# A five-layer graph network on one core: layer 0 as one stage with 10 dense chunks, and edge counts built between the strip units as 16-bit pairs

**Trace summary.** How to read it: one execution, slowest core, us unless ns; L and a number is a source line. 1 busy time by engine, 2 the same in 40 slices (tenths; PEclk the granted TensorE clock), 3 DMA queues, 4 the chain that set the end, 5 groups by cost and what they waited for, 6 DMA issues and landing times.

```text
span 5561.8 us, 63872 instructions
## 1 busy us (share of the span) xinstructions
PE 4745.6 (85%) x21358; PEld 3498.8 (63%) x21358; DVE 2355.7 (42%) x6086; ACT 3702.4 (67%) x3175; POOL 4023.2 (72%) x4195
## 2 busy tenths in 40 slices
PE   5566666668887999999899999989999988999997
PEld 3233333336666777777677777767777767777775
DVE  7687888852332333333333333323333332333333
ACT  3566666656665777776667777667677756777773
POOL 2577777777775777777677777767777776777776
PEclk9889888889998999999999999999999999999998
DMA  5755565566768777778777777977777787777775
GB/s 189 233 199 191 198 204 198 198 214 199 213 206 273 225 227 222 229 229 280 217 214 226 226 219 224 284 221 217 223 227 218 224 271 226 216 215 214 217 215 151
DMA packets 830906, 1222.34 MB, mean 220 GB/s; under 512 B 88449, under 2 KB 656130, under 8 KB 823954
## 3 DMA queue, kind: packets, MB, share of 16 engines
q1 hardware_dynamic: 629888, 669.78, 39.5%
q0 software_dynamic: 200288, 546.90, 31.8%
q10 hardware_dynamic: 434, 1.81, 0.1%
HBM read 1031.88 MB, written 186.25 MB: 219 GB/s over the span
## 4 chain that ended last, share of the span: by engine, by line
POOL 61%; issue 20%; PE 11%; DMA 4%; DVE 2%; ACT 1%; POOLq 1%; DVEq 0%; SPq 0%; ACTq 0%
POOL messages L826 61%; PE four_ps L1791 6%; DMA messages<-table,src_stage 3%; PE agg_ps L1681 2%; PE four_ps L1626 1%; DVE gate_r L1186 0%; PE r_ps L1697 0%; DMA raw<-adjacency 0%; PE agg_ps L1688 0%; PE z_ps L1697 0%; PE r_ps L1701 0%; PE z_ps L1701 0%; PE four_ps L1702 0%; PE r_ps L1634 0%; PE r_ps L1708 0%
## 5 line engine op out<-in xcount | busy, mean ns | idle before, releaser
L826 POOL DMA_INDIRECT messages<-table,src_stage x4151 | 3989.5, 961 | 1455.0 <-issue 1249.1
L1013 ACT ACTIVATE counts<-raw 128x2048 fp32r<-128x2048 uint8 x1624 | 2636.6, 1688 | 505.9 <-PE four_ps L1791 300.3
L1791 PE MATMUL four_ps<-counts,parts 128*128 128x512 f32 x11368 | 2794.0, 403 | 74.0 <-ACT counts L1013 58.7
L1791 PEld LDWEIGHTS four_ps<-counts,parts 128*128 128x128 f32 x11368 | 2151.9, 191 | 622.1 <-issue 164.1
L1285 DVE TENSOR_TENSOR selection<-agg_ps,dst_stage 128x1024 fp32r<-128x1024 bf16 x522 | 635.2, 1217 | 2420.6 <-PE agg_ps L1688 2417.3
L1681 PE MATMUL agg_ps<-messages,selection 128*128 128x256 f32 x4151 | 699.5, 316 | 424.8 <-DMA messages<-table,src_stage 424.3
L1681 PEld LDWEIGHTS agg_ps<-messages,selection 128*128 128x128 f32 x4151 | 593.9, 207 | 485.1 <-DMA messages<-table,src_stage 482.7
L988 ACT ACTIVATE room<-four_ps 128x784 uint8<-128x784 f32 x832 | 631.0, 821 | 343.8 <-PE four_ps L1752 341.9
L1752 PE MATMUL four_ps<-room 128*128 128x392 bf16 x1664 | 435.8, 364 | 204.7 <-ACT room L988 128.4
L1419 DVE TENSOR_SCALAR room<-room 128x392 bf16<-128x392 f16 x1664 | 443.3, 329 | 132.6 <-PE four_ps L1752 129.9
L1752 PEld LDWEIGHTS four_ps<-room 128*128 128x128 bf16 x1664 | 116.9, 102 | 494.6 <-issue 170.4
(11 more groups left out here) (175 smaller groups left out, 2468.4 us busy)
## 6 DMA issues: line engine op xcount, KB each, us to landing
raw<-adjacency SPq DMA_DIRECT2D x812, 448.0 KB, 4.2
adjacency<-room SPq DMA_DIRECT2D x52, 1568.0 KB, 6.1
messages<-table,src_stage POOLq DMA_INDIRECT x4151
parts<-table SPq DMA_DIRECT2D x35, 1792.0 KB, 13.4
table<-table_stage SPq DMA_DIRECT2D x108, 512.0 KB, 5.8
h_old<-states SPq DMA_DIRECT2D x120, 256.0 KB, 5.1
states<-h_new SPq DMA_DIRECT2D x108, 256.0 KB, 4.7
table<-room SPq DMA_DIRECT2D x12, 512.0 KB, 3.0
```

The lines of the kernel that those rows point to most:

```text
L826: nc.gpsimd.indirect_dma_start(messages[:, slot, t, :, :].rearrange("p i f -> p (i f)").bitcast(F32), None, table[k.layer % 2], bass.Indir ...
L1013: nc.scalar.activation(to, of, ACT.Copy).then_inc(expanded, 1)
L1791: last = mm(strip_ps, parts[:, block, half, :], counts[:, p % 2, at, :], start=(p == 0 and at == 0 and half == 0), stop=(p == PIECES - 1 a ...
```

**Starting point.**

| | us |
|---|---|
| median of 3 runs | 5568.71 |
| range of the runs | 5567.23 to 5568.88 |
| the profiled execution, its own time | 5563.56 |
| its span in the trace | 5561.8 |
| TensorE matmul busy | 4745.6 (85%) |
| GpSimd busy | 4023.2 (72%) |
| ScalarE busy | 3702.4 (67%) |
| VectorE busy | 2355.7 (42%) |

**Computes.**

```python
h = jnp.maximum(_layernorm(x, axis=-1), 0.0)
h = jnp.maximum(h @ enc_w1.T + enc_b1, 0.0) @ enc_w2.T + enc_b2
def step(h, w):                      # for each of the 5 conv_w
    m = h @ w
    agg = jax.ops.segment_sum(m[src], dst, num_segments=n_nodes)
    gi = agg @ gru_wih.T + gru_bih
    gh = h @ gru_whh.T + gru_bhh
    ...                              # r, z = sigmoid, n = tanh(i_n + r * h_n)
    return (1.0 - z) * n + z * h
out = jnp.maximum(jnp.maximum(h, 0.0) @ dec_w1.T + dec_b1, 0.0) @ dec_w2.T + dec_b2
return x + sigmoid(out)
```

**Patch.** Layer 0 becomes one stage of the same form as the later layers, with chunks 0 to 9 dense and the others gathered. The counts of all 13 dense chunks are still built in layer 0, but in the same steps as the strips of the first ten: each step has some sets of count products and some strip units, taken in turn. The first chunk's counts are built in the first 6 steps, and strips begin at step 9. Two products of a pair now go to one bank (the second one-hot is scaled by 256), so that one copy to 16 bits writes two counts, and ScalarE copies 392 values a pair instead of 784. Counts go to HBM by eighths of a chunk (64 columns) and come back as one run per partition and piece. In layer 0 widened counts use one buffer of two units, there are two one-hot buffers instead of three, and the keys go through HBM. The room for the descriptors of dynamic DMAs is halved. Layer 1 starts with six pieces done ahead, as layers 2 to 4 did.

```diff
-PAIRS = LAST - DENSE_CHUNKS
-EARLY = 12
-FIRST_PAIRS = 6
-FIRST_STRIPS = (7, 8, 9, 10, 11, 6)
+FIRST_DENSE = 10
...
+AHEAD, FRONT, LIGHT = 6, 12, 7
+FIRST_BUILT, FIRST_STRIP = 6, 9
...
+EIGHTH = 64
+EIGHTHS = CHUNK // EIGHTH
+HALF = EIGHTH // 2
+EIGHTH_PAIRS = EIGHTH // PAIR_NODES
+ALL_EIGHTHS = DENSE_CHUNKS * EIGHTHS
+ROW = PIECE * EIGHTH
+COUNT_BANKS = 3
...
-HOTS = 3
-LAYER_STEPS = GROUPS - DENSE_CHUNKS * STEPS
-LAYER_PIECES = DENSE_CHUNKS * PIECES
-Q_PAIRS = QUARTER // PAIR_NODES
+HOTS = 2
...
+def in_turn(a, b):
+    n = len(a) + len(b)
+    both = [(len(a) and (2 * i + 1) * n / len(a), True, x) for i, x in enumerate(a)]
+    both += [(len(b) and (2 * i + 1) * n / len(b), False, x) for i, x in enumerate(b)]
+    return [(first, x) for _, first, x in sorted(both)]
...
+    def __init__(self, layer):
+        self.layer = layer
+        self.first = layer == 0
+        self.dense = FIRST_DENSE if self.first else DENSE_CHUNKS
+        self.c0 = self.dense
+        self.gathered_chunks = LAST - self.dense
+        self.steps = GROUPS - self.dense * STEPS
+        self.n_pieces = self.dense * PIECES
+        self.end = self.steps - LIGHT
...
+    def sets_to(self, step):
+        if step < FIRST_BUILT:
+            return -(-CHUNK_SETS * (step + 1) // FIRST_BUILT)
+        return min(SETS, CHUNK_SETS - (CHUNK_SETS - SETS) * (step + 1 - FIRST_BUILT) // (self.end - FIRST_BUILT))
+    def units_to(self, step):
+        all_units = self.dense * STRIP_UNITS
+        return max(0, min(all_units, -(-all_units * (step + 1 - FIRST_STRIP) // (self.end - FIRST_STRIP))))
...
-    adjacency = nc.dram_tensor("adjacency", (4 * DENSE_CHUNKS, P, BLOCKS * QUARTER), U8, kind="Internal").ap()
+    adjacency = nc.dram_tensor("adjacency", (DENSE_CHUNKS, P, PIECES, EIGHTHS * ROW), U8, kind="Internal").ap()
+    keys = nc.dram_tensor("keys", (P, 2 * SUBS), F32, kind="Internal").ap()
...
+                first_layer(Stage(0))
+                for layer in range(1, LAYERS):
+                    layers(Stage(layer))
...
-            def store_quarter(q):
-                sp.wait_ge(counts_out, (q + 1) * Q_PAIRS)
-                sp.dma_start(adjacency[q, :, :], quarter_counts[:, q % 2, :]).then_inc(counts_stored[q % 2], 16)
+            def store_eighth(e):
+                sp.wait_ge(counts_out, (e + 1) * EIGHTH_PAIRS)
+                c, q = divmod(e, EIGHTHS)
+                sp.dma_start(adjacency[c, :, :, q * ROW:(q + 1) * ROW], eighth_rows[:, e % 2, :, :]).then_inc(counts_stored[e % 2], 16)
...
+                if k.first and p == 0:
+                    for u in range(2):
+                        sp.wait_ge(counts_stored[u], 16 * (i + 1) * EIGHTHS // 2)
+                sp.dma_start(raw[:, p % 2, :, :].rearrange("p q e -> p (q e)"), adjacency[i, :, k.piece(i, p), :]).then_inc(raw_loaded[p % 2], 16)
...
-                with pool.Fori(0, FIRST_PAIRS) as c:
-                    both_halves(k, c)
-                gather_half(k, FIRST_PAIRS, 0, [0])
             def layers(k):
                 pool.wait_ge(table_stored, 16 * CHUNKS * (k.layer + 1))
                 gather_half(k, k.c0 - 1, 1, [STEPS - 1])
-                with pool.Fori(k.c0, LAST) as c:
+                both_halves(k, k.c0)
+                with pool.Fori(k.c0 + 1, LAST) as c:
...
             def count_edges(q):
-                quarter = q // Q_PAIRS
-                u = quarter % 2
-                if q % Q_PAIRS == 0 and quarter > 1:
-                    act.wait_ge(counts_stored[u], 16 * (quarter // 2))
+                eighth, j = divmod(q, EIGHTH_PAIRS)
+                if j == 0:
+                    wait(act, counts_stored[eighth % 2], 16 * (eighth // 2))
                 act.wait_ge(built, q + 1)
-                at = q % Q_PAIRS * PAIR_NODES
-                to = quarter_counts[:, u, :].rearrange("p (k d) -> p k d", d=QUARTER)[:, :, at:at + PAIR_NODES]
-                of = four_banks[:, q % 2 * 2:q % 2 * 2 + 2, 0:KEYS]
-                nc.scalar.activation(to.rearrange("p k (b d) -> p b k d", d=SUB), of.rearrange("p b (k d) -> p b k d", d=SUB),
-                                     ACT.Copy).then_inc(counts_out, 1)
-            def building(k):
-                for step in range(BUILD_STEPS):
-                    i, s = divmod(step, STEPS)
-                    v = i + (k.v - 1)
-                    if i > 0 and s == 3:
-                        candidate(v, J)
-                    for q in range(sets_to(step - 1) * SET_PAIRS, sets_to(step) * SET_PAIRS):
-                        count_edges(q)
-                    if i > 0 and s == 1:
-                        gates(v, J)
-                    if i > 0 and s == 4:
-                        make_table(v, J, r_ps)
-                make_table(k.v + EARLY - 1, J, r_ps)
+                nc.scalar.activation(eighth_counts[:, eighth % 2, :, j * SUB:(j + 1) * SUB],
+                                     count_banks[q % COUNT_BANKS][:, 0:KEYS].rearrange("p (k d) -> p k d", d=SUB), ACT.Copy).then_inc(counts_out, 1)
...
+            def expand_unit(k, i, p, u):
+                a, e = UNITS[u]
+                unit = k.unit(i, p, u)
+                act.wait_ge(raw_loaded[p % 2], k.pieces_loaded(i, p))
+                if k.first:
+                    wait(act, unit_used, unit - (len(UNITS) - 1))
...
+                to = counts[:, 0 if k.first else p % 2, a:e, :].rearrange("p k (q d) -> p k q d", d=EIGHTH)
+                nc.scalar.activation(to, raw[:, p % 2, :, a * EIGHTH:e * EIGHTH].rearrange("p q (k d) -> p k q d", d=EIGHTH),
+                                     ACT.Copy).then_inc(expanded, 1)
...
+                    if t % 2 == 0:
+                        ops.tensor_scalar(key_hot[m % HOTS][:, t, :], key_cols, key, None, ALU.is_equal)
+                    else:
+                        ops.tensor_scalar(key_hot[m % HOTS][:, t, :], key_cols, key, 256.0, ALU.is_equal, ALU.mult)
...
+                    q = m * SET_PAIRS + t // 2
                     if t % 2 == 0:
-                        wait(pe, counts_out, m * SET_PAIRS + t // 2 - 1)
-                    last = mm(four_banks[:, t, 0:KEYS], low_hot[m % HOTS][:, t, :], key_hot[m % HOTS][:, t, :], start=True, stop=True)
+                        wait(pe, counts_out, q - (COUNT_BANKS - 1))
+                    last = mm(count_banks[q % COUNT_BANKS][:, 0:KEYS], low_hot[m % HOTS][:, t, :], key_hot[m % HOTS][:, t, :],
+                              start=(t % 2 == 0), stop=(t % 2 == 1))
...
+            def sum_unit(k, i, p, u):
+                a, e = UNITS[u]
+                if i == 0 and p % 2 == 0 and u == 0:
+                    pe.wait_ge(parts_loaded[k.piece(i, p) // 2], 16 * (k.layer + 1))
+                if p == 0 and u == 0:
+                    wait(pe, strip_out, i + k.strips)
+                pe.wait_ge(expanded, k.unit(i, p, u) + 1)
...
+                    for is_unit, n in in_turn(range(k.units_to(step - 1), k.units_to(step)), range(k.sets_to(step - 1), k.sets_to(step))):
+                        if is_unit:
+                            i, m = divmod(n, STRIP_UNITS)
+                            sum_unit(k, i, *divmod(m, len(UNITS)))
+                        else:
+                            build_counts(n)
...
-    nc = bacc.Bacc("TRN2", target_bir_lowering=False, num_devices=1, dynamic_dma_scratch_size=8192)
+    nc = bacc.Bacc("TRN2", target_bir_lowering=False, num_devices=1, dynamic_dma_scratch_size=4096)
```

More of the change, by code:

```diff
@@ L176, in __init__ @@
         self.staged = end[0] + 1 - first[0]
[L177 to L182, removed]
+        self.moves = LAST - self.c0
+        self.old_loads = (CHUNKS, 0) if self.first else (self.dense + 1, self.gathered_chunks)
+        earlier = [Stage(n) for n in range(layer)]
+        self.v = layer * CHUNKS
         self.group = sum(len(e.groups) for e in earlier) - (first[0] * STEPS + first[1])
@@ L202, in pieces_at @@
     def pieces_at(self, step):
-        before = AHEAD[min(1, self.layer - 1)] if step < 0 else self.pieces_to(step - 1)
+        before = AHEAD if step < 0 else self.pieces_to(step - 1)
         return [divmod(m, PIECES) for m in range(before, self.pieces_to(step))]
     def strip_end(self, i):
-        return next(t for t in range(-1, LAYER_STEPS) if self.pieces_to(t) >= (i + 1) * PIECES)
+        return next(t for t in range(-1, self.steps) if self.pieces_to(t) >= (i + 1) * PIECES)
     def spread_gru(self):
-        ready = [(self.strip_end(i) + 2, i) for i in range(DENSE_CHUNKS)]
@@ L234, in gathered, with late_portion @@
         return 16 * (self.tiles_before[slot] + sum(tiles_of(*g) for g in self.groups if g <= (c, s) and g[1] % SLOTS == slot))
-    def strip_chunk(self, i):
-        return FIRST_STRIPS[i] if self.first_strips else i
     def number_of(self, chunk):
[L241 to L244, removed]
         return self.order.index(chunk)
+    def late_portion(self):
+        return (self.dense * J - 1) // PORTION
     def piece(self, i, p):
-        if self.number > 1 and isinstance(i, int) and i == 0:
```

(194 more changed lines are left out.)

480 lines of the change are left out of this document (148 added, 332 removed).

**Predicted.** The prediction took layer 0 to be bound by GpSimd's gathers, with TensorE becoming as tight. Its terms, 339 + 20 - 35 = 324 us, taken from 5568.7 us, gave 5245 us, range 5190 to 5325.

**Effect.** The kernel now needs 4.9% less time.

The changed kernel takes 5293.29 us (median of 8 runs, 5288.7 to 5298.93), the kernel before 5567.97 us on the same chip: a ratio of 0.9506 (95% interval 0.9495 to 0.9516), 275 us less.

The account below looks back on a forecast made before the run.

Parts of the forecast that it names:

- the gathers that layer 0 no longer makes: Layer 0, GpSimd's path: 33 groups of 8 tiles go, 264 gathers at 1.28 us each, a gain of 339 us.
- The cost of the tighter stage: Layer 0: in-order waits between widening, copies and products, with shallower buffers, take 35 us off the gain.
- TensorE would be as tight as GpSimd: Layer 0: TensorE's strips, count products, sums and GRU come to 1180 to 1230 us, against about 1190 us for 933 gathers.
- ScalarE fits: Layer 0: ScalarE's 280 units of 1.62 us and half-sized count copies, near 450 + 400 us, fit in the stage.
- The joint: Layer 0 and layer 1's start: one stage instead of two drops a joint, and pieces are done ahead; 20 us gained.
- The 1.22 us a gather: End of layer 0 before the change: 41 gathers in 50 us, read as 1.22 us each.
- The rival, that less descriptor room holds back every gather: All remaining 3887 gathers: 0.1 us more each would cost 389 us, ending near 5630 us; chance of slower 0.05.

**Why the prediction was right in its direction and range, and where its sum was off.**

**The main cause is the gathers that layer 0 no longer makes.** A gather is one indirect DMA that GpSimd starts for a tile of edges. The prediction took 33 groups of 8 gathers out of the path that bounds the stage, at 1.28 us each, 339 us. The traces show 264 gathers fewer (4151 and 3887), which at the old layer 0's 1537 / 1194 = 1.287 us are 340 us. With 6 dense chunks (those that TensorE sums from the whole table, without gathers) in place of 10, and everything else of the change kept, layer 0 makes 256 gathers more and the kernel takes 0.9958 of the time before, instead of 0.9506: nine tenths of the gain go. What the form of the stage brings by itself is 0.4%.

**The cost of the tighter stage was mis-sized: 35 us forecast, about 65 measured.** The remaining 931 gathers take 1.358 us each, not 1.287: 931 x 0.071 = 66 us. The prediction saw that TensorE would be as tight as GpSimd (it is 92% busy in the middle of the stage, GpSimd 71%), and that waits in order between ScalarE's widening of counts, its copies of new counts from PSUM, and TensorE's products would come on top. What it had too small is their price. TensorE's work was no larger than forecast: 1089 us of busy time between the first and the last gather, and at most 44 in the break behind it, where the prediction had 1180 to 1230.

**The step "ScalarE fits" was wrong as it was put.** By its sum ScalarE fits: it is 75% busy from 300 to 1300 us, and its count copies took 362 us where 400 was forecast. But widened counts have one buffer of two units in layer 0, so ScalarE can widen a unit only when TensorE has used the one two before, and its copies wait in the same order behind that. Four edits each gained part of the loss, as the kernel's time shows it: half of the count products left out, some 20 us; each eighth of a chunk's counts stored as one run per partition instead of 14 short ones, some 32 us; only half of the columns widened, some 51 us; half of the products and the long runs together, some 62 us. With half of the widening, or with products and stores cut together, the gathers were back at 1.29 to 1.30 us. No engine was full, and cuts to TensorE's work, to ScalarE's and to the stores all helped, halving the widening the most of the single ones. This fits a loop of TensorE, ScalarE and the stores. The loop itself is inferred from the waits: a deeper buffer of widened counts, which would test it, was not tried, nor was a third buffer for the one-hot rows.

TensorE's busy share misleads here: it is 92% in the middle of layer 0, and yet leaving out half of the count products, which took 65 us from its busy time in 1000 us, bought some 20 us. With half of the widening left out TensorE was 94% busy and the gathers had their own pace. The Trainium skill (Perfetto Trace Analysis, Identifying the Most-Contended Engine) says that matmul busy time is no good measure of how close TensorE is to its roofline, since pipelined matmuls look smaller in a trace. In this trace the share is no good measure of how much time hangs on TensorE either; the reason given there was not tested.

**Stores in short runs were not in the prediction.** The eighths of the counts go to HBM in runs of 448 bytes, and packets under 512 bytes rose from 88449 to 272561. The same bytes in runs of 6272 took the DMA share from 0.85 to 0.78 and the copies' wait for stores from 39.3 to 16.2 us. The Trainium skill (DMA: Bandwidth & Descriptors, Specifications) gives 512 bytes as the least transfer for full rate; the runs agree that shorter ones cost, and don't show where the border lies.

**The joint was forecast at +20 us and gave -6.** The old joint between layer 0's two stages had cost the gathers only one wait of 9.9 us for staged indices. The break before layer 1 grew from 38.2 to 44.2 us, even with six pieces of layer 1 made ahead: it ends with the store of the last table rows. The form of the stage doesn't make it longer by itself: with 6 dense chunks it was 28.6 us. With half of the products left out and stores in long runs it was 30.9 us, with half of the widening 44.9 us, so the growth comes with the work that the stage took on; which part of it was not isolated. The 1.22 us a gather that the prediction read at the end of layer 0 counts gathers that its window cuts; they start 1.25 us apart, and the sum did not use it.

The terms as measured: 340 - 66 - 6 + 2 (layers 1 to 4, 3815.0 and 3813.1 us) = 270 us, and the spans differ by 269.6 us.

**The rival, that less descriptor room holds back every gather, did not come.** 2956 gathers of the later layers kept their rate (3815.0 us before, 3813.1 after), and the mean gather took 960 ns, before 961.

**What to carry to other kernels.**

Where the queue that paces a kernel has spare engines beside it, moving work from that queue pays its full rate per item until another chain takes over, and one setting with the old amount of work tells this from the effects of the new form. An engine that fits by its sum can still hold the pace when it and another wait for each other over a buffer of two, as ScalarE at 75% busy seems to here: price the waits, and not only the sums. Before a layout turns one long run into many short ones to make a later load simpler, look whether anything waits for the store.

**What the runs showed of the hardware that was not expected.**

A gather's own pace depended on the stretch: 1.28 to 1.30 us while counts were built and nothing held them (mean 987 ns of busy time from 300 to 1100 us of the kernel before) and 1.25 us in the later layers (955 ns from 1800 to 2600 us), with about 0.3 us of issue in both. What lengthens some of them was not isolated. A copy from PSUM of 392 values a partition, to 16 bits, takes 496 ns, and one of 784, to bytes, takes 821 ns: half the values cost 60%.

TensorE's granted clock was 0.88 from 300 to 1200 us of the kernel before, where it idled a third of the time, and 0.98 from 300 to 1300 us of the changed one, where it seldom did: nearly always the upper level, 2.4 GHz. With half of the count products left out it was 0.96.
